# One of four quads of an audio tower: sampling positions and weights repeated over the partitions through DRAM instead of by selector matmuls

### What does this kernel compute?

```python
# tokens: deformable 1-D convolution, K = 16 taps, W = 46 windows, 64 channels, D = 128
off = einsum('bwkc,ock->bow', xr, w_off) + b_off
dy, dx = off[:, 0::2], off[:, 1::2]
px = w * K + k + dx                                  # sampling position of every tap
val = max(0, 1 - |dy|) * (linear interpolation of x at px)
h = concat(cls_token, einsum('bckw,dck->bwd', val, w_def) + b_def) + positions
# attention, sequence of 47, additive: scores + W2 . tanh(hq + hk + b1)
h = h + attention(layernorm(h))
# 8 experts, top 2, and a shared one, width 128
h = h + moe(layernorm(h))
```

### Which lines change?

- Quad 3 has no `px` steps. Its local positions and its weights, 16 rows of each, are stored from SBUF to DRAM by SyncE (`spill`) and read back repeated over the partitions (`spread`), the positions in four transfers of one sequence each, the weights in two of 64 partitions. ScalarE takes the absolute values in place in five passes (`abs`), and VectorE's `hat` follows on each.
- For quad 3, `pos` leaves out the split in three parts, HT is laid out by sequence (HTB), and `dense` waits for its own sequence alone.
- ScalarE builds half of pos_sel and all of wy_sel; VectorE built both before.
- The orders of TensorE, ScalarE and VectorE are new, and SyncE's loads have an order too: quad 3's input, the first pack of constants and the experts' weights have moved among the bands. X_BY_DMA and Y_BY_DMA name the quads that go through DRAM; BY_VECTOR is empty, so `vpx` runs nowhere.

```diff
+X_BY_DMA = (3,)
+Y_BY_DMA = (3,)
+BY_VECTOR = ()
+BROADCASTS = [(z, i) for z in range(QUADS) for i in range(BCN) if z not in (X_BY_DMA if i < PXB else Y_BY_DMA)]
+NTH = {step: n for n, step in enumerate(BROADCASTS)}
+SPLITS = [z for z in range(QUADS) if z not in X_BY_DMA or z not in Y_BY_DMA]
+ABSOLUTES = [(z, i) for z in range(QUADS) for i in range(HATS) if z in (X_BY_DMA if i < HATS - 1 else Y_BY_DMA)]
...
+    "sync": (
+        "turned1 bands0 turned2 turned3 load0 bands1 spill3 bands3 bands2 spread3.1 spread3.0 spread3.2 spread3.3 spread3.4 "
+        "load1 "
...
+def locals_of(z):
+
+    return z + 1 + sum(k <= z for k in SPLITS)
...
+            def load_pack(i):
+                pack, arrived = (("mats", mats_in), ("experts", experts_in))[i]
+                sp.dma_start(packs[pack], consts[pack]).then_inc(arrived, 16)
+
+            def spill(z):
+
+                sp.wait_ge(local_ready, locals_of(z))
+                if z in X_BY_DMA:
+                    sp.dma_start(x_rows[z].rearrange("b t w -> t b w"),
+                                 local[z % 2][0:K, :].rearrange("t (b w) -> t b w", b=QB)).then_inc(x_spilled[z], 16)
+                if z in Y_BY_DMA:
+                    sp.dma_start(y_rows[z], local[z % 2][64:64 + K, :]).then_inc(y_spilled[z], 16)
+
+            def spread_rows(z, b):
+
+                if b < QB:
+                    sp.wait_ge(x_spilled[z], 16)
+                    wait(sp, dense_full, QB * (z - 1))
+                    sp.dma_start(HTB[z % 2][:, b, :, :].rearrange("p t w -> p (t w)"),
+                                 x_rows[z, b].rearrange("t w -> (t w)").unsqueeze(0).broadcast_to([128, K * W])).then_inc(
+                                     x_spread[z][b], 16)
+                    return
+                sp.wait_ge(y_spilled[z], 16)
+                for h in range(2):
+                    sp.dma_start(WY[z][64 * h:64 * h + 64, :, :].rearrange("p q n -> p (q n)"),
+                                 y_rows[z, KP * h:KP * h + KP].rearrange("t n -> (t n)").unsqueeze(0).broadcast_to(
+                                     [64, KP * QT])).then_inc(y_spread[z], 16)
...
-            load_turned(1)
-            load_bands(0)
-            load_turned(2)
-            load_bands(1)
-            load_turned(3)
-            load_bands(2)
-            sp.dma_start(packs["mats"], consts["mats"]).then_inc(mats_in, 16)
-            load_bands(3)
-            sp.dma_start(packs["experts"], consts["experts"]).then_inc(experts_in, 16)
+            stages = {"turned": load_turned, "bands": load_bands, "spill": spill, "spread": spread_rows, "load": load_pack}
+            run(ORDER["sync"], stages)
...
+            act.activation(pos_sel[:, K // 2:K, :], cs["tapsel"][:, K // 2:K].unsqueeze(2).broadcast_to([128, K // 2, 128]),
+                           ACT.Copy).then_inc(wy_sel_ready, 1)
+            act.activation(wy_sel[:, :, :].rearrange("p q (h c) -> p (q h) c", h=2),
+                           cs["tapsel"][:, K:2 * K].unsqueeze(2).broadcast_to([128, K, C]), ACT.Copy).then_inc(wy_sel_ready, 1)
...
+            def absolute(z, i):
+
+                if i < QB:
+                    act.wait_ge(x_spread[z][i], 16)
+                    act.activation(HTB[z % 2][:, i, :, :], HTB[z % 2][:, i, :, :], ACT.Abs, bias=cs["row_neg"]).then_inc(abs_ready, 1)
+                else:
+                    act.wait_ge(y_spread[z], 32)
+                    act.activation(WY[z][:, :, :], WY[z][:, :, :], ACT.Abs).then_inc(abs_ready, 1)
...
-            dve.tensor_copy(pos_sel[:, :, :], cs["tapsel"][:, 0:K].unsqueeze(2).broadcast_to([128, K, 128])).then_inc(
+            dve.tensor_copy(pos_sel[:, 0:K // 2, :], cs["tapsel"][:, 0:K // 2].unsqueeze(2).broadcast_to([128, K // 2, 128])).then_inc(
                 pos_sel_ready, 1)
-            dve.tensor_copy(wy_sel[:, :, :].rearrange("p q (h c) -> p (q h) c", h=2),
-                            cs["tapsel"][:, K:2 * K].unsqueeze(2).broadcast_to([128, K, C])).then_inc(wy_sel_ready, 1)
...
-                dve.tensor_tensor(hi, r, rowband, ALU.subtract).then_inc(local_ready, 1)
+                if z in SPLITS:
+                    dve.tensor_tensor(hi, r, rowband, ALU.subtract).then_inc(local_ready, 1)
                 dve.tensor_tensor(t, r, rowband, ALU.subtract).then_inc(local_ready, 1)
-                dve.wait_ge(local_ready, 2 * z + 2)
-                wait(dve, bc_full, BCN * (z - 1))
+                if z not in SPLITS:
+                    return
+                dve.wait_ge(local_ready, locals_of(z))
+                wait(dve, bc_full, sum(step[0] <= z - 2 for step in BROADCASTS))
                 split(local[z % 2][:, :], parts3[z % 2][:, :]).then_inc(split_ready, 1)
...
-                dve.wait_ge(bc_read, BCN * z + 2 * i + 2 if i < HATS - 1 else BCN * (z + 1))
-                t = HT[z % 2][:, 4 * i:4 * i + 4, :] if i < HATS - 1 else WY[z][:, :, :]
+                x_part = i < HATS - 1
+                if (z, i) in ABSOLUTES:
+                    dve.wait_ge(abs_ready, ABSOLUTES.index((z, i)) + 1)
+                    t = HTB[z % 2][:, i, :, :] if x_part else WY[z][:, :, :]
+                else:
+                    steps = [(z, 2 * i + k) for k in range(2)] if x_part else [(z, k) for k in range(PXB, BCN)]
+                    for by_vector, read in ((False, bc_read), (True, vbc_read)):
+                        own = [NTH[step] for step in steps if (step in BY_VECTOR) == by_vector]
+                        if own:
+                            dve.wait_ge(read, evicted(by_vector, own[-1] + 1))
+                    t = HT[z % 2][:, 4 * i:4 * i + 4, :] if x_part else WY[z][:, :, :]
...
+                if b == 0 or z in X_BY_DMA:
+                    pe.wait_ge(hat_ready, HATS * z + (b + 1 if z in X_BY_DMA else HATS - 1))
                 if b == 0:
-                    pe.wait_ge(hat_ready, HATS * z + HATS - 1)
                     pe.wait_ge(xb_in[z], 16)
                 wait(pe, vt_ready, n - 1)
                 for j in range(BANDS):
                     w0, w1 = CW * j, min(CW * j + CW, W)
                     for h in range(2):
                         dst = bank[DNB[n % 2]][64 * h:64 * h + 64, 0:KP * W].rearrange("p (q w) -> p q w", w=W)[:, :, w0:w1]
-                        mm = pe.matmul(dst, XB[z][:, b, j, :], HT[z % 2][:, KP * h:KP * h + KP, W * b + w0:W * b + w1],
+                        taps = slice(KP * h, KP * h + KP)
+                        hats = HTB[z % 2][:, b, taps, w0:w1] if z in X_BY_DMA else HT[z % 2][:, taps, W * b + w0:W * b + w1]
+                        mm = pe.matmul(dst, XB[z][:, b, j, :], hats,
                                        start=True, stop=True, skip_group_check=True)
...
+    x_rows = nc.dram_tensor("x_rows", (QUADS, QB, K, W), f32, kind="Internal").ap()
+    y_rows = nc.dram_tensor("y_rows", (QUADS, K, QT), f32, kind="Internal").ap()
+    audio_tower(nc, opening, turned, banded, consts, x_rows, y_rows, out)
```

The orders, as far as they touch quads 2 and 3 (before -, after +):

```diff
@@ "tensor" @@
-        "dense1.3 px2.9 px2.10 px2.11 setup tok0 dense2.0 cena0 px3.0 px3.1 px3.2 dense2.1 vara0 px3.3 px3.4 hid0 px3.5 "
-        "dense2.2 px3.6 px3.7 px3.8 spra0 hsc0 px3.9 px3.10 dense2.3 px3.11 ypart0 dense3.0 dense3.1 sco0 est0.0 dense3.2 "
-        "dense3.3 est0.1 tok1 val0 cena1 turn0 vara1 warm2 hid1 av0 hsc1 spra1 cenb0 flg ypart1 varb0 gate0 val1 sco1 est1.0 "
...
+        "warm8 warm8 conv0 warm1 place0 warm5 conv1 place1 px0.0 px0.1 px0.2 px0.3 px0.4 px0.5 px0.6 px0.7 conv2 px0.8 px0.9 "
+        "px0.10 place2 px0.11 px1.0 dense0.0 px1.1 px1.2 px1.3 conv3 dense0.1 px1.4 px1.5 px1.6 setup px1.7 place3 px1.8 px1.9 "
+        "dense0.2 px1.10 px1.11 dense0.3 px2.0 px2.1 px2.2 dense1.0 px2.3 dense1.1 px2.4 px2.5 dense1.2 px2.6 dense1.3 px2.7 "
+        "px2.8 px2.9 tok0 px2.10 px2.11 cena0 dense2.0 vara0 hid0 dense2.1 dense2.2 hsc0 spra0 dense2.3 dense3.0 ypart0 "
+        "dense3.1 sco0 dense3.2 est0.0 dense3.3 est0.1 tok1 val0 cena1 flg turn0 vara1 av0 hid1 cenb0 hsc1 spra1 varb0 gate0 "
...
@@ "scalar" @@
-        "px2.11 setup sqa0 px3.0 px3.1 px3.2 px3.3 hidc0 px3.4 px3.5 px3.6 px3.7 px3.8 px3.9 px3.10 px3.11 tanh0.0 yev0 tanh0.1 "
...
+        "px2.10 px2.11 abs3.0 sqa0 abs3.1 abs3.2 hidc0 abs3.3 abs3.4 yev0 tanh0.0 tanh0.1 exp0 vev0 sqa1 ptc0 hidc1 shares sqb0 "
```

More of the change, by code:

```diff
@@ L92 @@
     ),
+    "sync": (
+        "turned1 bands0 turned2 turned3 load0 bands1 spill3 bands3 bands2 spread3.1 spread3.0 spread3.2 spread3.3 spread3.4 "
+        "load1 "
+    ),
 }
-FRONT = {"warm", "heat", "conv", "place", "px", "dense", "flg", "setup", "shares", "off", "pos", "hat", "far", "constants", "vt", "dist"}
+FRONT = {"turned", "bands", "spill", "spread", "load", "warm", "heat", "conv", "place", "px", "dense", "flg", "setup", "shares", "off", "pos", "hat", "vpx", "abs", "far", "constants", "vt", "dist"}
 def again(engine, u):
@@ L103, in again, with evicted @@
                     for unit, rest in [(step[len(name)], step[len(name) + 1:])] if unit == "0")
+def locals_of(z):
```

(63 more changed lines are left out.)

### Where does the old version spend its time?

How to read it: one execution, slowest core, us unless ns; L and a number is a source line. 1 busy time by engine, 2 the same in 40 slices (tenths; PEclk the granted TensorE clock), 3 DMA queues, 4 the chain that set the end, 5 groups by cost and what they waited for, 6 DMA issues and landing times.

```text
span 116.0 us, 3237 instructions; the slowest of 8 cores (113.8 to 116.0 us)
## 1 busy us (share of the span) xinstructions
PE 103.3 (89%) x1132; PEld 73.2 (63%) x1132; DVE 71.8 (62%) x169; ACT 49.5 (43%) x104; POOL 22.7 (20%) x38
## 2 busy tenths in 40 slices
PE   4979749896799999999989989998899999999960
PEld 4949426784689758877966675865356755555520
DVE  0196485677845881799876406988974388751530
ACT  5000585677348504977401244853731424535000
POOL 6991573007000064400000020120000210000000
PEclk9999995999859999999999999999999999999999
DMA  2999999999810000000000000000000000010002
GB/s 45 286 288 302 317 324 327 345 314 335 284 37 0 0 6 0 3 6 0 6 3 0 6 0 0 0 6 0 0 0 0 8 3 0 0 66 0 3 8 69
DMA packets 1891, 9.85 MB, mean 85 GB/s; under 512 B 208, under 2 KB 464, under 8 KB 1616
## 3 DMA queue, kind: packets, MB, share of 16 engines
q1 hardware_dynamic: 1872, 9.61, 26.2%
HBM read 9.22 MB, written 0.39 MB: 83 GB/s over the span
## 4 chain that ended last, share of the span: by engine, by line
PE 66%; DMA 13%; DVE 7%; issue 6%; ACT 3%; POOL 1%; DVEq 0%; SPq 0%; ACTq 0%; POOLq 0%
PE bank L821 12%; PE bank L1023 9%; PE bank L858 9%; PE bank L998 7%; DMA opening<-in_turned 7%; PE bank L805 6%; DMA opening<-in_opening 6%; PE bank L1010 3%; PE bank L881 2%; PE bank L898 2%; PE bank L979 2%; PE bank L785 2%; PE bank L890 2%; PE bank L943 2%; PE bank L951 1%
## 5 line engine op out<-in xcount | busy, mean ns | idle before, releaser
L406 ACT ACTIVATE HT<-bank,opening 128x368 f32<-128x368 f32 x32 | 16.0, 572 | 6.0 <-PE bank L805 5.8
L821 PEld LDWEIGHTS bank<-HT,XB 128*64 128x64 f32 x448 | 15.3, 146 | 3.6 <-issue 3.3
L821 PE MATMUL bank<-HT,XB 128*64 128x56 f32 (+1 forms) x448 | 16.7, 232 | 0.7 <-DVE HT L535 0.7
L998 PE MATMUL bank<-Z,c_experts 128*128 128x376 f32 x36 | 13.7, 485 | 0.4 <-ACT mixed L487 0.2
L1023 PE MATMUL bank<-mixed,c_experts 128*128 128x376 f32 x36 | 13.6, 481 | 0.0
L747 DVE TENSOR_TENSOR mixed<-hidden,bank 128x376 f32<-128x376 f32 x16 | 8.6, 544 | 7.4 <-PE bank L1023 3.6
L368 POOL TENSOR_TENSOR ry<-var,minus_half 94x4 f32<-94x4 f32 x4 | 4.3, 1069 | 44.0 <-DVE var L591 44.0
L487 ACT ACTIVATE hidden<-bank,c_mats 128x376 f32<-128x376 f32 x16 | 9.1, 572 | 6.4 <-PE bank L998 3.8
L535 DVE TENSOR_SCALAR HT<-HT 128x736 f32<-128x736 f32 x16 | 9.5, 616 | 3.6 <-ACT HT L406 3.4
L538 DVE TENSOR_TENSOR VT<-bank,WY 128x368 f32<-128x368 f32 x16 | 8.4, 536 | 4.8 <-PE bank L821 4.8
L858 PE MATMUL bank<-VT,c_mats 128*128 128x368 f32 x32 | 10.4, 477 | 0.5 <-DVE VT L538 0.5
(11 more groups left out here) (138 smaller groups left out, 155.4 us busy)
## 6 DMA issues: line engine op xcount, KB each, us to landing
XB<-in_banded SPq DMA_DIRECT2D x4, 896.0 KB, 11.8
XT<-in_turned SPq DMA_DIRECT2D x2, 736.0 KB, 9.3
c_experts<-in_experts SPq DMA_DIRECT2D x1, 1152.0 KB, 20.3
c_mats<-in_mats SPq DMA_DIRECT2D x1, 1072.5 KB, 15.3
opening<-in_turned SPq DMA_DIRECT2D x1, 736.0 KB, 8.2
opening<-in_opening SPq DMA_DIRECT2D x1, 624.0 KB, 4.3
out<-h SPq DMA_DIRECT2D x2, 188.0 KB, 2.3
opening<-in_opening SPq DMA_DIRECT2D x1, 368.0 KB, 6.4
```

Source lines behind the costliest of these rows:

```text
L406: act.activation(HT[z % 2][:, 2 * i:2 * i + 2, :], src, ACT.Abs, bias=cs["row_neg"]).then_inc(bc_read, 1)
L821: mm = pe.matmul(dst, XB[z][:, b, j, :], HT[z % 2][:, KP * h:KP * h + KP, W * b + w0:W * b + w1], start=True, stop=True, skip_group_check= ...
L998: pe.matmul(cols(UPB[n % 2]), w1e[:, E if k == 0 else k - 1, :], Z2[u][:, :], start=True, stop=True).then_inc(up_full, 1)
```

### How long did it take before?

| | |
|---|---|
| median of 3 runs | 118.06 us (117.48 to 118.29) |
| the profiled execution | 117.9 us, span 116.0 us on the slowest core, 113.8 to 116.0 us over the cores |
| TensorE matmuls busy | 103.3 us (89%) |
| VectorE busy | 71.8 us (62%) |
| ScalarE busy | 49.5 us (43%) |
| GpSimd busy | 22.7 us (20%) |
| moved by DMA | 9.85 MB, nearly all before 33 us |

### What happened to the run time?

Slower: a run takes 8.3% more time than it did.

| | before | after |
|---|---|---|
| median | 118.18 us (117.48 to 123.01, 4 executions) | 129.22 us (126.92 to 131.71, 4 executions) |
| ratio | | 1.083, 95% interval 1.064 to 1.101: slower |
| the profiled execution | 117.9 us, cores 113.8 to 116.0 us | 126.92 us, cores 120.9 to 125.3 us |
| granted TensorE clock, by core | 0.971 to 1.000 | 0.918 to 0.966 |
| TensorE busy | 103.3 us (89%) | 105.4 us (84%) |

What follows compares the result with a forecast made beforehand. The prediction took TensorE to bound the kernel, nearly alone after quad 2's input lands at 16.8 us. It summed 118.06 - 2.9 (selectors) + 0.5 (lost filler) - 0.2 (order) = 115.5 us, range 113.0 to 118.3 us.

Steps and rivals of the forecast that it cites:

- the transfers should fit: Quad 3's 2.3 MB of repeated reads take 7 us at 327 GB/s, about 33 to 42 us, ahead of its dense products after 50.
- its way to 119.5 us: Repeated reads at half the rate make dense products and the norm's chain wait 3 to 4 us; slower by over 1%: 0.15.
- Its other way: SyncE, held in order by quad 3's spill, issues bands of quads 3 and 2 late: 3 to 4 us; slower: 0.15.
- 2.9 us for the selectors: Between the dense products and unit 0's first layer norm, 24 selector matmuls leave TensorE, busy 1.12 + 1.48 + 0.33 us.
- 0.5 us for lost filler: Unit 0's first norm chain loses some 2 us of quad 3's selectors as filler; dense products replace them, losing 0.5 us.
- another 0.2 for the order: The new order was given 0.2 us of further gain.
- I count nothing: Selectors shared with ScalarE start quad 0 about 1 us sooner, but TensorE waits for quad 2's input at 16.8 us: no gain.

### Why was the prediction wrong?

The prediction gave 115.5 us (range 113.0 to 118.3) and a gain; measured were 129.22 us, ratio 1.083 (1.064 to 1.101).

**The main cause.** The 2.3 MB of repeated reads share the DMA engines with TensorE's own instructions. From 34 to 37 us on they fill the queues, the next 16 KB of TensorE's instructions land at 51.5 us (mean of the cores), and TensorE stops in the middle of a dense product, at the same matmul on all 8 cores, for 4.3 us on average and 5.9 at most. In each such stop exactly 1211 of TensorE's instructions stand ahead of it. Around it the clock is at half for 6.8 to 13.7 us on each core. With the reads left out and all else kept, the packet lands at 44.8 us, no core stops, and the kernel took 121.7 us (kernel before in the same call: 118.76).

That it is the traffic and not the wait for its data is shown by a kernel that makes quad 3 by selectors again: adding the same store and reads, into buffers that no engine waits for until long after, took it from 127.8 (124.14 to 129.78) to 134.82 us (133.83 to 137.62). Of two cores in step up to 50.8 us the one whose packet was late stopped for 6.56 us while the other went on. Five of its cores stopped behind the same 1211 instructions in another order, a sixth 256 instructions on, one packet later. With the experts' 1.15 MB loaded ahead of the reads and not behind them the stop shrank from 4.3 to 2.2 us, and the time was 126.63 us (124.58 to 128.16, where the changed kernel's range is 126.92 to 131.71).

The new order had a share too: without the reads TensorE reached the first instruction of this packet only 1.5 to 2.0 us behind its landing, where the kernel before had 5.7 to 6.5 us.

**The step that failed: "the transfers should fit".** The prediction counted 7 us at 327 GB/s, from 33 to 42 us, and asked only whether the data are there in time. The amount was right, and the start, the rate and the question were not. The reads were issued from 34.2 to 37.0 us on, the queues moved 141 to 182 GB/s from 36 to 48 us (on the slowest core), and the last read landed between 47.8 and 55.1 us; with rows that differ from partition to partition the same transfers moved 273 and 253 GB/s from 36 to 44 us on the same core. The prediction had named half the rate as its way to 119.5 us, by dense products and a norm that wait for data. This part is small: with faster reads the kernel still took 126.82 us, and with ScalarE's norm steps put ahead of the wait, which made the norm's first part 1.1 us shorter, 129.24 us. Its other way, that SyncE's waiting for quad 3's positions would make the bands of quads 3 and 2 late, didn't come true: quad 2's bands landed 2.6 to 6.0 us before TensorE took them up. So a slower kernel was among its cases, with 3 to 4 us, but not for the reason that made it 11 us slower. What the prediction left out is that queues which rest aren't free: they carry the instructions too, and it put nothing for that.

**The gain was mis-sized as well.** The prediction took off 2.9 us for the selectors, gave back 0.5 us for lost filler and took off another 0.2 for the order, 2.6 us in all. Without the repeated reads, the stretch in which quad 3's selectors had stood, from the first token product to unit 1's, took 20.34 us on every core instead of 21.69: a gain of 1.35 us, half of the sum. TensorE's idle time in it rose by 0.94 us (0.24 to 1.18), where 0.5 had been allowed, and 0.48 us of quad 2's selectors had moved into it. Unit 1's token product comes 2.2 us sooner than before (56.3 and 58.5 us), but 0.9 of these lie ahead of the first token product, which differs by more than that between executions of the same code (means of the cores: 36.8 us in the kernel before, 35.7 in it without two filler pairs that stand far behind). Behind unit 1's token product the new order takes 52.7 us at the full clock, for 52.3.

**"I count nothing" for selectors that are ready sooner held.** The first token product starts at 36.5 us, 36.8 before, which is within that difference.

**A second loss was not seen: the clock in unit 1's attention.** The prediction took the part behind unit 1's token product as moved and not changed. In the profiled execution of the changed kernel TensorE falls to half clock for 3.4 us there on six of eight cores (the slowest core's clock averages 0.83 from 80 to 90 us), which costs 1.5 us. Without the repeated reads two cores were at half clock for 17.1 us and took 31.7 and 31.8 us for a stretch that takes 24.7 at the full clock; the slowest core sets the time, and this is why that kernel stood above the kernel before, at 121.7 us. In the profiled execution of the kernel before no core falls there. The stretch stands on an edge: the kernel before with only its two filler pairs left out, which the new order also lacks, fell on four of eight cores and took 122.33 us (118.33 with them); over all its executions 17 of 64 cores had a mean clock under 0.95, against 2 of 88 with them. But putting the old TensorE order and its fillers back into the kernel without reads gave 121.0 us, with two new waits of 1.1 and 1.6 us and falls on seven cores, of 3.4 to 10.2 us in all. So that the fillers matter in the kernel before is shown; which of the new order's waits lets the clock fall is open. In the changed kernel and in that without the reads the falls of 3.4 us begin within 0.6 us of the end of a wait of 0.72 us for ScalarE, which the cores that didn't fall have too; the two of 17.1 us begin 10 us behind the token product, with no wait of over 0.35 us since. It is also open how the two losses add: the changed kernel with both mended was not run.

The Trainium skill (DMA: Bandwidth & Descriptors, "Queues, rings and completion order") says that a DMA engine takes turns between the queues that have work, a packet at a time. If that were all, a block of instructions would stand behind a few packets only. Here it landed 6.7 us later with the reads than without (51.5 and 44.8 us). Once it moved it took 1.1 to 1.4 us with the reads and 0.9 to 1.4 without. The trace shows when it moved and not when it was asked for, so where it waited stays open.

### What carries over to other kernels?

When a change moves work to DMA queues that look idle, look for the rows of the instruction queue and for how many instructions TensorE runs through in the stretch: in the kernel before a new block landed every 5 to 10 us from 41 to 57 us, where small matmuls stand close, and bulk reads at such a time stopped the engine where the program has no wait. A stop of one engine at the same instruction on all cores, released by nothing but "issue", is its mark, and the remedy to try first is to send less at a time or elsewhere in the span; a third less behind and among the reads halved the mean stop here. And where filler matmuls stand in an order, ask what the clock does without them before an order is searched anew.

### What did the runs show of the hardware?

- With 11.5 KB of freshly stored DRAM read into all partitions the queues moved 155 and 182 GB/s in two stretches of 4 us, with distinct rows of an input in pieces of the same size 273 and 253 GB/s (both core 3).
- A late block of instructions costs twice: 1.2 to 5.9 us of standing still, and then 56 dense matmuls in 3.2 us where the full clock takes 1.82.
- The stops stand behind 1211 or 1467 of TensorE's instructions, 256 apart, with one packet of 16 KB landing in between, so by these figures one instruction takes 64 bytes (an estimate: 16,384 / 256).
- TensorE resumes 1.2 to 1.7 us behind the landing of its 16 KB.
- Two filler pairs (0.69 us of TensorE) were worth 4.0 us of the kernel before, 118.33 against 122.33 us, by the granted clock alone: on the cores whose clock did not fall, the stretch took the same 24.2 us with them and without.
